# A recurrent layer: position products in halves, an unrolled main loop with rings of four, values centred ahead

**Profiler page.** One profiled execution on the slowest core, in us unless ns is written; L12 is line 12 of the kernel. 1 busy time (PEld: TensorE's weight loads), 2 busy tenths in 40 slices (PEclk: granted clock), 3 DMA queues, 4 the chain that ended last, 5 costly groups with the idle time before them and its releaser, 6 DMA issues. The chain is left out here.

```text
span 1065.7 us, 19688 instructions
## 1 busy us (share of the span) xinstructions
PE 841.4 (79%) x7088; PEld 681.2 (64%) x7088; DVE 568.8 (53%) x1464; ACT 417.6 (39%) x897; POOL 390.6 (37%) x427
## 2 busy tenths in 40 slices
PE   3799649856966159994479999299999889879598
PEld 1577547634755159994366667278888767667376
DVE  4478322237965624441760566765555558769521
ACT  0466412124755134441665443332222257567000
POOL 4685253645515715542020333530000166159000
PEclk9899659977985579997669555589999989969556
DMA  8910121110002122211501121000000000000000
GB/s 343 387 42 3 45 68 50 34 47 2 2 7 75 46 57 59 56 36 37 219 2 33 51 65 51 0 1 1 1 0 0 0 2 3 2 1 1 0 10 30
DMA packets 34440, 49.80 MB, mean 47 GB/s; under 512 B 5657, under 2 KB 25776, under 8 KB 33587
## 3 DMA queue, kind: packets, MB, share of 16 engines
q1 hardware_dynamic: 29090, 39.11, 11.0%
q0 software_dynamic: 4608, 8.23, 2.6%
q10 hardware_dynamic: 656, 1.32, 0.3%
HBM read 33.25 MB, written 15.33 MB: 46 GB/s over the span
## 5 line engine op out<-in xcount | busy, mean ns | idle before, releaser
L1350 ACT ACTIVATE l2f_sg<-l2f_ps_g 128x512 f32<-128x512 f32 x64 | 38.2, 599 | 102.9 <-PE l2f_ps_g L184 102.9
L2091 PEld LDWEIGHTS l2a_ps_k<-l2a_vb,l2a_work 64*64 64x64 f32 x512 | 48.6, 219 | 25.7 <-issue 17.7
L1404 PEld LDWEIGHTS l2f_ps_y<-late_w,l2f_h 128*128 128x128 f32 x512 | 61.9, 191 | 2.4
L752 POOL DMA_INDIRECT l_tokens<-y_rows,l1f_where x40 | 40.4, 1009 | 62.1 <-DVE y_rows L922 54.5
L1404 PE MATMUL l2f_ps_y<-late_w,l2f_h 128*128 128x128 f32 x512 | 62.1, 275 | 0.0
L400 POOL MEMSET l3a_vb<- 128x1152 f32 x4 | 4.5, 1172 | 145.6 <-POOLq L96 145.6
L1301 DVE SCALAR_TENSOR_TENSOR x<-l2f_ps_y,l2f_gate,x 128x128 f32 (+1 forms) x128 | 37.0, 346 | 36.4 <-PE l2f_ps_y L1404 36.4
L1289 DVE TENSOR_TENSOR l2f_h<-l2f_sg,l2f_ps_u 128x512 f32<-128x512 f32 x64 | 43.6, 686 | 21.7 <-PE l2f_ps_u L184 17.6
L1782 POOL TENSOR_TENSOR l2a_work<-l2a_work 128x512 f32<-128x512 f32 x16 | 21.7, 1355 | 85.0 <-DVE l2a_work L1878 42.9
L2091 PE MATMUL l2a_ps_k<-l2a_vb,l2a_work 64*64 64x17 f32 x512 | 50.2, 266 | 2.3 <-POOL l2a_work L1782 2.3
L2207 POOL DMA_INDIRECT pe_rows<-in_rpe,hops x32 | 31.4, 982 | 45.7 <-issue 26.6
(11 more groups left out here) (487 smaller groups left out, 2411.5 us busy)
## 6 DMA issues: line engine op xcount, KB each, us to landing
l_weights<-in_L_experts SPq DMA_DIRECT2D x1, 6144.0 KB, 30.8
l_weights<-in_L_experts SPq DMA_DIRECT2D x1, 4096.0 KB, 12.9
l2a_work<-max_scratch SPq DMA_DIRECT2D x32, 128.0 KB, 3.0
late_w<-in_L_experts SPq DMA_DIRECT2D x1, 3072.0 KB, 12.2
l_slots_in<-pe_rows SPq DMA_DIRECT2D x1, 2580.0 KB, 39.3
l1f_rows<-l_slots_in SPq DMA_DIRECT2D x16, 129.0 KB, 2.2
l_tokens<-pe_rows SPq DMA_DIRECT2D x1, 2048.0 KB, 43.6
l2a_khop<-l_tokens SPq DMA_DIRECT2D x8, 256.0 KB, 4.5
```

The source lines that it names most:

```text
L752: nc.gpsimd.indirect_dma_start(out=tokens, out_offset=bass.IndirectOffsetOnAxis(ap=where[0:n, ch % 8, a:a + 1], axis=0), in_=y[0:n, ch % 2 ...
L1350: nc.scalar.activation(sg[:, f % 2, :], ps_g[:, f % 2, :], ACT.Silu).then_inc(s["act_ready"], 1)
L1404: mm = nc.tensor.matmul(ps_y[:, e % 2, r], h[:, e % 2, f, r], w_down(e, f), start=f == 0, stop=f == NF - 1)
L2091: mm = nc.tensor.matmul(ps_k[r, k % 2, (C + 1) * h:(C + 1) * (h + 1)], cw[r, k % 2, S * h:S * h + S], vb[r, k % 2, h, :], start=True, stop ...
```

**Timings so far.**

| what | us or share |
|---|---|
| time, median of 3 runs | 1056.44 (1050.4 to 1061.95) |
| the profiled execution's own time | 1067.42 |
| its span in the profile | 1065.7 |
| TensorE busy | 841.4 (79%) |
| weight loads busy | 681.2 (64%) |
| VectorE busy | 568.8 (53%) |
| ScalarE busy | 417.6 (39%) |
| GpSimd busy | 390.6 (37%) |
| stage of the recurrent layer, first to last instruction | about 502 to 679 |
| its main loop, first score product to last variance | about 585 to 670 |

**Computes.**

```python
def _mlstm_forward(q, k, v, igate_w, igate_b, fgate_w, fgate_b, rpe, ln_w, ln_b, hops):
    pos_emb = rpe[hops]
    gate_in = jnp.concatenate([q, k, v], axis=-1)
    ig = gate_in @ igate_w.T + igate_b
    fg = gate_in @ fgate_w.T + fgate_b
    ...
    log_f = jax.nn.log_sigmoid(fg)
    csum = jnp.cumsum(log_f, axis=-1)
    ...
    log_D = log_fg_matrix + ig[:, :, None, :]
    max_log_D = jnp.max(log_D, axis=-1, keepdims=True)
    D = jnp.exp(log_D - max_log_D)
    k_scaled = kh / np.sqrt(DH).astype(np.float32)
    pe = pos_emb.reshape(Sq, Sq, NH, DH)
    k_hop = jnp.einsum('bhvc,vmhc->bhvm', qh, pe)
    qk = jnp.einsum('bhsd,bhtd->bhst', qh, k_scaled)
    C = (qk + k_hop) * D
    normalizer = jnp.maximum(jnp.abs(jnp.sum(C, axis=-1, keepdims=True)), jnp.exp(-max_log_D))
    Cn = C / (normalizer + EPS)
    h = Cn @ vh
    mu = jnp.mean(h, axis=-1, keepdims=True)
    var = jnp.mean(jnp.square(h - mu), axis=-1, keepdims=True)
    hn = (h - mu) / jnp.sqrt(var + LN_EPS)
    ...
x = x + _L2_xattn_ref(_layernorm(x, axis=-1), ctx_1024, ctx_1024, ...)
```

**Patch.**

- All position products go in halves of eight tiles: first 16 over tiles 0 to 7, then 16 over tiles 8 to 15. Three stand in TensorE's queue ahead of tile 8 of the preparation and four ahead of tile 12 (before: four halves after tile 11).
- VectorE adds the rows of the next four tiles before it spreads those of the last four. GpSimd spreads no tile; ScalarE spreads eight instead of seven.
- The main loop is unrolled; its buffers are rings of four, the scores' PSUM banks too; scores run three tiles ahead. GpSimd writes its product over the decay.
- The 16 weighted products of a tile alternate between the partition halves (before: eight on one, then eight on the other).
- The values are centred per head once, in the first layer's experts (`routed_experts`), and stored to DRAM; the loop loads those. Mean, division and centring leave the loop: the variance gets 1e-5 times the squared normalizer added, in place of dividing first.

```diff
 def routed_experts(...):
+                if values:
+                    sp.dma_start(v_all[:].rearrange("p t h c -> p t (h c)"), values[0]).then_inc(v_in, 16)
                 sp.wait_ge(s["sent"], 16 * NT * choices)
                 for ch in range(chunks):
+                    if values and ch == 4:
+                        sp.wait_ge(v_ready, 2)
+                        sp.dma_start(values[1], v_all[:].rearrange("p t h c -> p t (h c)")).then_inc(values[2], 16)
...
                 set_gates()
+                if values:
+                    dve.wait_ge(v_in, 16)
+                    v = v_all[:, :, :, 0:16]
+                    nc.vector.tensor_reduce(v_mean[:], v, AX.X, ALU.add).then_inc(v_ready, 1)
+                    dve.wait_ge(v_ready, 1)
+                    nc.vector.scalar_tensor_tensor(out=v, in0=v_mean[:].unsqueeze(3).broadcast_to([P, NT, 8, 16]),
+                                                   scalar=-1.0 / 16, in1=v, op0=ALU.mult, op1=ALU.add
+                                                   ).then_inc(v_ready, 1)
...
 def mlstm(...):
-    HOPS = ([(j, 0, 8) for j in range(HOPS_AHEAD)] + [(j, 0, NT) for j in range(HOPS_AHEAD, 16)]
-            + [(j, 8, 8) for j in range(HOPS_AHEAD)])
+    HOPS = [(j, first) for first in (0, 8) for j in range(16)]
+    CUM_AT, TURN_AT, MAX_AT, FLOOR_AT = 10, 12, 16, 19
...
-        mb, dt, sc, cw = (work[:, k] for k in range(4))
+        dt = [work[:, 1, 0], work[:, 1, 1], work[:, 3, 0], work[:, 3, 1]]
+        sc = [work[:, 2, 0], work[:, 2, 1]]
+        mb = [work[:, 0, 0], work[:, 0, 1], xn[:].rearrange("p t d -> p (t d)"), xT[:].rearrange("p t d -> p (t d)")]
+        score_banks = [ps_a[:, 0, :], ps_a[:, 1, :], ps_x[:, 0, :], ps_x[:, 1, :]]
...
 GpSimd
-                pool.wait_ge(s["xT_ready"], NT - 3)
-                spread_q(nc.gpsimd, NT - 4).then_inc(s["q0_ready"], 1)
-                    nc.gpsimd.tensor_tensor(cw[:, u], sc[:, u], dt[:, u], ALU.mult).then_inc(s["cw_ready"], 1)
+                    nc.gpsimd.tensor_tensor(dt[t % 4], sc[t % 2], dt[t % 4], ALU.mult).then_inc(s["cw_ready"], 1)
...
 VectorE
+                add_rows(0)
+                normalise(0)
+                for q in range(1, 4):
+                    add_rows(q)
+                    spread(q - 1)
+                    normalise(q)
                 dve.wait_ge(s["gate_mm"], NT)
...
+                spread(3)
                 dve.wait_ge(s["act_out"], 2)
...
-                    then(nc.vector.reciprocal(nr, nr))
-                    then(nc.vector.tensor_tensor(h4, h4, nr.unsqueeze(3).broadcast_to([P, 2, NH, C]), ALU.mult))
-                    then(nc.vector.tensor_reduce(nr, h4, AX.X, ALU.add))
-                    nc.vector.scalar_tensor_tensor(out=h4, in0=nr.unsqueeze(3).broadcast_to([P, 2, NH, C]),
-                                                   scalar=-1.0 / C, in1=h4, op0=ALU.mult, op1=ALU.add
-                                                   ).then_inc(s["cen_ready"], 2)
+                    step.then(nc.vector.scalar_tensor_tensor(out=nr, in0=nr, scalar=1e-5, in1=nr,
+                                                             op0=ALU.mult, op1=ALU.mult))
+                    nc.vector.scalar_tensor_tensor(out=var[:, pair, :], in0=var[:, pair, :], scalar=1.0 / C, in1=nr,
+                                                   op0=ALU.mult, op1=ALU.add).then_inc(s["var_ready"], 2)
...
+                mask_max(0)
+                mask_max(1)
+                for i in range(NT + 2):
+                    if i < NT:
+                        scores(i)
+                    if i + 2 < NT:
+                        mask_max(i + 2)
+                    if i % 2 and i >= 3:
+                        finish(i - 3)
...
 ScalarE
+                root(0)
+                for q in range(4):
+                    take_turned(q)
+                    if q == 3:
+                        ...
+                    spread(4 * q)
+                    if q < 3:
+                        root(q + 1)
+                    spread(4 * q + 2)
+                    for n in {1: range(0, 3), 2: range(3, 7)}.get(q, ()):
+                        copy_hop(n)
+                for n in range(7, len(HOPS)):
...
 TensorE
                 for t in range(NT):
+                    for n in {8: range(0, 3), 12: range(3, 7)}.get(t, ()):
+                        hop(n)
                     pe.wait_ge(s["xn_ready"], t + 1)
...
-                        for b in range(2):
-                            r = slice(S * b, S * b + S)
-                            for h in range(NH):
-                                mm = nc.tensor.matmul(ps_k[r, k % 2, (C + 1) * h:(C + 1) * (h + 1)],
-                                                      cw[r, k % 2, S * h:S * h + S], vb[r, k % 2, h, :],
-                                                      start=True, stop=True)
+                    for h in range(NH):
+                        for b in range(2):
+                            r = slice(S * b, S * b + S)
+                            mm = nc.tensor.matmul(ps_k[r, k % 2, (C + 1) * h:(C + 1) * (h + 1)],
+                                                  dt[k % 4][r, S * h:S * h + S], vb[r, k % 4, h, :],
+                                                  start=True, stop=True)
...
+                for t in range(3):
+                    score(t)
+                for t in range(NT):
+                    if t + 3 < NT:
+                        score(t + 3)
+                    weigh(t)
```

More of the change, by code:

```diff
@@ L96, in stage @@
     nc.all_engine_barrier()
[L99 to L112, removed]
 def norm_stats(nc, stack, sems, tag, stats, twice=False, rstd_ready=None):
@@ L632, in _, with routed_experts @@
                         scores(i + 1)
-def routed_experts(nc, tag, g, route, weights, weights_loaded, gates, tokens, prefetch):
+def routed_experts(nc, tag, g, route, weights, weights_loaded, gates, tokens, prefetch, values=None):
     with stage(nc) as (stack, sems):
@@ L1704, in mlstm @@
                  "s_ready", "m1_ready", "exp_ready", "sc_ready", "cw_ready", "o_ready", "sums_ready",
-                 "chain", "cen_ready", "sq_ready", "var_ready", "root_ready", "rs_ready", "gained", "scaled0", "scaled1", "gates_done", "gate_mm")
+                 "sq_ready", "var_ready", "root_ready", "rs_ready", "gained", "scaled0", "scaled1", "gates_done", "gate_mm")
         s = {n: sem(f"l2a_{n}") for n in names}
         fetched = [sem(f"l2a_fetched{q}") for q in range(4)]
-        tile_in = [sem(f"l2a_tile_in{k}") for k in range(2)]
-        v_in = [sem(f"l2a_v_in{k}") for k in range(2)]
+        tile_in = [sem(f"l2a_tile_in{k}") for k in range(4)]
+        v_in = [sem(f"l2a_v_in{k}") for k in range(4)]
         scratch = nc.dram_tensor("max_scratch", (2, NT, NH, S), F32).ap()
@@ L1747, in _ @@
                                      .rearrange("(t p) d -> p t d", p=P)).then_inc(fetched[q], 16)
-                for u in range(2):
-                    load_v(u, u)
+                sp.wait_ge(v_stored, 16)
+                for t in range(4):
+                    load_v(t, t)
                 load_late(sp)
@@ L1754, in _ @@
                 sp.wait_ge(s["max_stored"], 16)
-                def body(t, u, edge):
-                    if edge is None or t >= 2:
-                        sp.wait_ge(s["m1_ready"], t - 1)
-                    for b in range(2):
[L1760 to L1765, removed]
+                for t in range(NT):
+                    if t == 2:
+                        sp.wait_ge(s["xT_ps_ready"], NT)
+                        sp.wait_ge(s["gate_mm"], NT)
+                        sp.wait_ge(s["q0_ready"], NT // 2)
+                        sp.wait_ge(s["q1_ready"], NT // 2)
+                    if t >= 4:
+                        sp.wait_ge(s["m1_ready"], t - 3)
+                    for b in range(2):
+                        src = scratch[b, t:t + 1].rearrange("a h s -> a (h s)").broadcast_to([S, NH * S])
+                        sp.dma_start(mb[t % 4][S * b:S * b + S, :], src).then_inc(tile_in[t % 4], 16)
+                    if t >= 4:
+                        sp.wait_ge(s["o_ready"], t - 3)
+                        load_v(t, t % 4)
             @block.gpsimd
             def _(pool):
-                pool.wait_ge(s["xT_ready"], NT - 3)
-                spread_q(nc.gpsimd, NT - 4).then_inc(s["q0_ready"], 1)
                 pool.wait_ge(s["xn_ready"], NT)
@@ L1775, in _, with weights @@
                 pool.wait_ge(s["gates_done"], 1)
-                def weights(t, u, edge):
+                def weights(t):
                     pool.wait_ge(s["exp_ready"], t + 1)
                     pool.wait_ge(s["sc_ready"], t + 1)
-                    if edge is None or t >= 2:
-                        pool.wait_ge(s["o_ready"], t - 1)
-                    nc.gpsimd.tensor_tensor(cw[:, u], sc[:, u], dt[:, u], ALU.mult).then_inc(s["cw_ready"], 1)
+                    nc.gpsimd.tensor_tensor(dt[t % 4], sc[t % 2], dt[t % 4], ALU.mult).then_inc(s["cw_ready"], 1)
```

(150 more changed lines are left out.)

97 lines of the change are left out of this document (25 added, 72 removed).

**Estimate beforehand.** The prediction took TensorE at the low clock to bound the recurrent layer's main loop. It counted 19 us from alternation, 2 us at the end and 0 before the loop, and forecast 1035 us, range 1014 to 1053.

**Effect.** Change in run time: -3.3%.

| what | before | after |
|---|---|---|
| median of the comparison's runs, us | 1059.2 (1050.4 to 1068.59) | 1022.6 (1021.5 to 1044.73) |
| ratio, with its 95% interval | | 0.9674 (0.9617 to 0.9731): faster by 3.3% |
| span of the profiled execution, us | 1065.7 | 1019.7 |
| recurrent layer, VectorE's first instruction to the next stage's first, us | 177.77 | 146.73 |
| of it up to the first weighted sum | 87.26 | 86.55 |

The ratio compares 1056.44 with 1022.0 us, the medians without the slow runs, 1068.59 before and 1044.73 after. The two profiles lie 46.0 us apart. The recurrent layer accounts for 31.0 of them, the last stage of the program, whose code is unchanged, for 16.1; all the rest together differs by about 1 us. The two parts have different causes.

A forecast was written before the change was run, and what follows sets the result against it.

The forecast's parts named there:

- What bounds the loop: Recurrent layer's main loop: TensorE at the low clock, busy in all of 50 us at granted clock 0.50.
- The main cause: Main loop: weighted products alternating between partition halves overlap, bringing a tile's sums from 3.19 us to about 1.9.
- The step that failed: Main loop: rings of four, unrolled code and shorter VectorE chain shorten waits TensorE mostly lacks; no gain given.
- The size of the loop's term: Main loop: alternation brings a tile to about 3.8 us, 16 times 1.2 us, 19 us in all.
- The tail: End of the recurrent layer: VectorE has less work with the centring gone, worth another 2 us.
- Before the loop: Preparation: 8 us from VectorE waits and products moved ahead, offset by ScalarE's late evictions and queued products; counted 0.

**Why the prediction was right, and where it was short.**

The prediction said 1035 us with a range of 1014 to 1053; 1022.6 was measured. Direction, bound and main cause were right; what it put at nothing, the rings, the shorter chain and the work ahead, was worth 8.0 us of the loop alone and was needed for the alternation to pay.

- **What bounds the loop.** It said that TensorE's own time at the low clock does. Right: before the change TensorE was busy in all of 50 us at a granted clock of 0.50, after it in 29.72 of 30 us at 0.51.
- **The main cause.** It said that alternating the weighted products between partitions 0 to 63 and 64 to 127 lets them overlap, estimated at 3.19 to 1.9 us a tile from other products on separate row groups in the same trace. Measured: 1.89 us. Those other products stand on four row groups and take 47 ns in place of 120, a factor of 2.6; how a factor of 1.7 for two halves follows from them the prediction does not say, so that the estimate came out to 0.01 us is in part luck. With the old order alone put back in the changed kernel, the sums take 3.19 us again, the stretch from first to last weighted sum grows from 48.1 to 67.9 us, and the kernel takes 1044.05 us instead of 1022.6. The Trainium skill states on the page "TensorE: Matmul & The Clock Gate", section "The mechanism", that a weight load overlaps products in flight only when the row groups differ. The order of issue acts here as that would have it, with 57 ns a record against 98; that it is the weight loads which overlap, no trace here shows. Operands and results change halves together, so which of the two matters is open as well.
- **The step that failed.** It said that rings, unrolled code and the shorter chain shorten waits that TensorE mostly does not have, and gave them no term in the loop. Yet with the old order of the products the rest of the change alone took the loop from 75.9 to 67.9 us, 8.0 us, mostly at its start: the scores of two more tiles stand ahead of the first sum, the wait there is 0.57 us in place of 2.27, and the first tile passes at the high clock. And the alternation needs the rest: alone in the old kernel it let TensorE finish its sums sooner and then wait about 2 us for GpSimd every second tile, and the loop fell from 75.9 to 68.5 us, by 7.3 us and not by the 19 of the prediction. Both together saved 27.7 us, 12.4 more than the two apart.
- **The size of the loop's term.** 19 us were predicted, 27.7 measured. The alternation was sized well where the rest is there: taking it out of the changed kernel cost 19.7 us. With the scores formed one tile ahead, as before, the loop kept the new pace of 3.73 us and took 55.5 us, 20.3 less than before. The other 7.4 us come with forming scores three tiles ahead: the scores of two tiles, 3.8 us, leave the stretch by filling the wait before the first sum, and four tiles pass at 2.05 us at the high clock in place of one. Why the clock then stays high longer is not shown. The prediction had no term for that.
- **The tail.** The centring gone was to bring 2 us at the end. Measured: 14.7 to 12.0 us, and 2.1 us come back when division and centring are put back in the loop.
- **Before the loop.** It said 0, because ScalarE would evict late and products would queue ahead of tiles. Measured: 0.7 us. The wait of 4.66 us for VectorE was traded for waits of 2.84 and 5.46 us for ScalarE. Centring the values in the first layer showed no cost: in the profiles the recurrent layer starts at 502.58 us in place of 502.48.
- **Not foreseen.** The layer gives 31.0 us, while the medians that the ratio compares differ by 34.4 (1056.44 to 1022.0) and the two profiles by 46.0. The last stage, with unchanged code, took 61.6 us in the profile before and 45.5 after, because the granted clock rose late in the one and early in the other. That this is not the change's doing is shown in part: among variants that differ only in the recurrent layer's loop it took 45.3 to 63.1 us. Whether the change shifts how often the low clock is granted there is open, and the totals do not rule it out. Of 8 runs of the changed kernel, four with either order of the weighted products, 7 lie within 1.7 us of the lowest with their order; of 18 runs of the kernel before, 4 lie as near to the lowest, 1049.37 us. So the 3.4 us between the layer's gain and the medians' stay unexplained.

**What to carry to other kernels.**

When products use half of the partitions, issue them alternately on the two halves; it costs a swap of two loops, and here it took the sums of a tile from 3.19 to 1.89 us. Expect the next wait to appear at once: the swap alone gave 7.3 us of loop time, and no gain of the whole kernel clear of the noise (0.996 of before, 0.9911 to 1.0009); together with rings, work done ahead and a shorter chain on VectorE it gave 27.7. When one stage's clock wanders by 16 us from profile to profile, judge a change by the stretch that it touches, and the total only by many runs.

**What the runs showed of the hardware.**

- In the loop before, TensorE's clock was 1.00 at the first scores, fell during the first weighted sums (0.58 from 590 to 591 us) and then stayed at 0.50, although TensorE was busy in all of 50 us from 597 to 647. In the changed kernel it was 1.00 for the first four tiles and fell during the sums that came after a wait of 2.88 us. With the old order of the weighted products put back in the changed kernel it fell at the end of the second tile's sums, with no wait since the first tile's.
- At clock 1.00 the alternation helps as much: the sums of a tile take 1.04 us from start to start, against 1.76 with eight products on one half and then eight on the other.
- In the last stage a block of products took 4.0 us at 0.50 and 2.2 us at 1.00. In the profiles of eight kernels with the same code there, the stage took 45.3 to 45.6 us four times, 54.3 twice, and 61.6 and 63.1 once each. With VectorE's division and centring put back into the changed loop the layer was 21.9 us shorter than before, and the one run, 1049.35 us with a last stage of 63.1, showed next to nothing of it beside a run of the kernel before at 1050.29.
